# V's tiles in rows of 144 half-precision values instead of 129

**Profiler page.** The page is one execution under the profiler, slowest core; times in us unless marked ns, Lnnn a source line. Parts: engine busy times, 40 slices in busy tenths (PEclk is TensorE's granted clock), DMA queues, the critical chain, the costliest instruction groups (busy, mean ns, idle before and its releaser), DMA issues. The chain is left out here.

```text
span 2786.6 us, 83179 instructions
## 1 busy us (share of the span) xinstructions
PE 2692.4 (97%) x34176; PEld 1723.9 (62%) x34176; DVE 2343.3 (84%) x4203; ACT 2446.4 (88%) x4760; POOL 2274.3 (82%) x1919
## 2 busy tenths in 40 slices
PE   6999999999999999999999999999999999889997
PEld 3566666666666666656666666666666666656664
DVE  6888888999988998768888888898998898578775
ACT  5999999999999999889999999999999999856553
POOL 4898989999999998789899999999999999613233
PEclk9999999999999999999999999999999999999998
DMA  4222222111122222122222122221222212221210
GB/s 133 48 55 57 55 56 73 42 36 35 37 42 42 42 42 42 23 87 55 57 55 53 40 45 42 42 42 42 42 42 42 42 40 83 81 76 46 91 54 23
DMA packets 207100, 144.89 MB, mean 52 GB/s; under 512 B 157824, under 2 KB 181632, under 8 KB 206720
## 3 DMA queue, kind: packets, MB, share of 16 engines
q1 hardware_dynamic: 206720, 139.58, 20.8%
HBM read 51.20 MB, written 37.88 MB: 32 GB/s over the span
## 5 line engine op out<-in xcount | busy, mean ns | idle before, releaser
L554 POOL TENSOR_TENSOR p_l<-p_f,p_h 128x512 f16<-128x512 f32 x1536 | 1946.1, 1295 | 91.0 <-ACT p_h L628 88.2
L681 DVE TENSOR_REDUCE mx<-ps_aux 128x1 f32<-128x512 f32 x2048 | 1349.3, 681 | 298.6 <-PE ps_aux L855 291.3
L627 ACT ACTIVATE p_f<-ps_score 128x512 f32<-128x512 f32 x2048 | 1272.6, 623 | 17.6 <-PE ps_score L884 17.5
L628 ACT ACTIVATE p_h<-ps_score 128x512 f16<-128x512 f32 x2048 | 1283.5, 628 | 0.0
L909 PEld LDWEIGHTS ps_ctx<-v_hi_one_lo,p_h 128*128 128x128 f16 x16384 | 891.3, 97 | 244.9 <-POOL p_l L554 1.2
L909 PE MATMUL ps_ctx<-v_hi_one_lo,p_h 128*128 128x65 f16 (+1 forms) x16384 | 920.9, 194 | 1.1 <-POOL p_l L554 1.0
L909 PE MATMUL ps_ctx<-v_hi_one_lo,p_l 128*128 128x65 f16 x8192 | 791.3, 192 | 0.0
L883 PE MATMUL ps_score<-q_hilo,k_hihi 128*128 128x512 f16 x2048 | 776.9, 379 | 4.7 <-ACT p_h L628 3.4
L884 PE MATMUL ps_score<-q_hi_max,k_lo_one 65*128 65x512 f16 x2048 | 778.6, 380 | 0.0
L855 PE MATMUL ps_aux<-k_hihi,q_hilo 128*128 128x512 f16 x2048 | 621.7, 382 | 15.2 <-DVE xTl L760 7.2
L699 DVE TENSOR_TENSOR p_l<-p_f,p_h 128x512 f16<-128x512 f32 x512 | 538.4, 1052 | 18.6 <-ACT p_h L628 18.6
(11 more groups left out here) (186 smaller groups left out, 2155.2 us busy)
## 6 DMA issues: line engine op xcount, KB each, us to landing
v_heads<-v_new SPq DMA_DIRECT2D x64, 258.0 KB, 2.0
v_hi_one_lo<-v_heads SPq DMA_DIRECT2D x32, 516.0 KB, 6.1
heads<-ctx_n SPq DMA_DIRECT2D x128, 128.0 KB, 2.0
x_all<-heads SPq DMA_DIRECT2D x8, 2048.0 KB, 9.1
k_hihi<-hi_st SPq DMA_DIRECT2D x62, 256.0 KB, 4.4
q_hi_max<-hi_st SPq DMA_DIRECT2D x32, 256.0 KB, 3.5
k_lo_one<-lo_st SPq DMA_DIRECT2D x32, 256.0 KB, 4.3
q_hilo<-hi_st SPq DMA_DIRECT2D x31, 256.0 KB, 3.2
```

What stands on the lines that cost most here:

```text
L554: nc.gpsimd.tensor_tensor(p_l[:, r], p_f[:, r], p_h[:, r], ALU.subtract).then_inc(lo_pool, 1)
L627: nc.scalar.activation(p_f[:, r], ps_score[:, bank], ACT.Exp, scale=exp_scale)
L628: nc.scalar.activation(p_h[:, r], ps_score[:, bank], ACT.Exp, scale=exp_scale).then_inc(exp_done, 1)
L681: nc.vector.reduce_max(mx[:, blk % 2, tt, ch:ch + 1], ps_aux[:, n % SIDE], AX_X).then_inc(max_read, 1)
```

**Starting point.**

| what | value |
|---|---|
| median of three runs | 2787.41 us (2786.87 to 2787.42) |
| the profiled execution's own time | 2788.39 us |
| its span | 2786.6 us |
| TensorE matmuls busy | 2692.4 us, 97% |
| ScalarE busy | 2446.4 us, 88% |
| VectorE busy | 2343.3 us, 84% |
| GpSimd busy | 2274.3 us, 82% |
| value matmuls, first and last start | 75.3 and 2415.4 us |
| v_heads written | 64 times 258.0 KB |
| v_hi_one_lo loaded | 32 times 516.0 KB, 6.1 us from issue to landing |
| mean granted TensorE clock | 0.993 of full speed |

**Reference program.**

```python
q = jnp.einsum('bsd,dhk->bshk', x, Wq) + bq
k = jnp.einsum('bsd,dhk->bshk', x, Wk) + bk
v = jnp.einsum('bsd,dhk->bshk', x, Wv) + bv
scores = jnp.einsum('bqhk,bshk->bhqs', q, k) * scale
attn = jax.nn.softmax(scores, axis=-1)
ctx = jnp.einsum('bhqs,bshk->bqhk', attn, v)
```

**Patch.** A row of V, one head of one token, becomes 144 values wide: the high part at 0, ones at 64, zeros to 71, the low part at 72, zeros from 136 to 143. Before, it was 129 wide with the low part at 65. All buffers that hold such rows follow (v_new, v_hi_one_lo, v_heads), and two memsets fill the added columns of v_new.

```diff
-    VW = 2 * K + 1
+    V_LOW = K + 8
+    VW = V_LOW + K + 8
...
-                nc.gpsimd.tensor_tensor(v_new[:, n % 4, :, K + 1:VW], v_wide[:, n % 2].rearrange("p (h k) -> p h k", k=K),
+                nc.gpsimd.tensor_tensor(v_new[:, n % 4, :, V_LOW:V_LOW + K], v_wide[:, n % 2].rearrange("p (h k) -> p h k", k=K),
                                         v_new[:, n % 4, :, 0:K], ALU.subtract).then_inc(v_ready, 1)
...
             nc.vector.memset(v_new[:, :, :, K:K + 1], 1.0)
+            nc.vector.memset(v_new[:, :, :, K + 1:V_LOW], 0.0)
+            nc.vector.memset(v_new[:, :, :, V_LOW + K:VW], 0.0)
...
-                    v_one, v_lo = V[u][:, kt, 0:K + 1], V[u][:, kt, K + 1:VW]
+                    v_one, v_lo = V[u][:, kt, 0:K + 1], V[u][:, kt, V_LOW:V_LOW + K]
...
-    v_scratch = nc.dram_tensor("v_heads", (B, P, S // P, wqk.shape[1], wqk.shape[2] + 1), F16, kind="Internal").ap()
+    v_scratch = nc.dram_tensor("v_heads", (B, P, S // P, wqk.shape[1], wqk.shape[2] + 16), F16, kind="Internal").ap()
```

**Effect.** Run time stayed within half a per cent, down by 0.31%.

The changed kernel takes 2778.16 us (median of 7 runs, 2776.77 to 2780.63) against 2787.24 us of the kernel before on the same chip: a ratio of 0.9969, 95% interval 0.9959 to 0.9978, about 9 us faster. The profiled execution took 2779.29 us, with a span of 2777.5 us and a granted TensorE clock of 0.993, as before.

The account below looks back on a forecast made before the run. The prediction took TensorE to set the pace through the attention heads. It summed 2787.4 - 0 (saving) + 0 (additions) to 2787 us, range 2779 to 2790.

Parts of the forecast that it names:

- TensorE sets the pace in the heads: Attention heads: TensorE's key steps follow without a gap, 24576 value matmuls in all, so any saving from aligned V shows there.
- the trace of before already held the comparison: Old kernel's value product: tiles 8 and 9, eight of 24 matmuls aligned, against 10 and 11, none: no gain shown.
- 30.6 ns per matmul would stay: Value product in the heads: likeliest saving none, each matmul keeping its 30.6 ns (0.735 us over 24).
- the gain is bounded at 10 us: Value product: the rounding limit for eight matmuls, taken over 24 matmuls and 1024 pairs, allows about 10 us at most.
- at most 0.003 us: Tiles 8 and 9: most that aligning eight matmuls could be worth after rounding, in rows ending at 0.01 us.
- what is added is small: Two memsets before the first x lands, 30 bytes more per head and token in V's trips; counted as 0.
- the 0.4 us that would have cost 6 us: Opening, TensorE waiting on values: wider strides cost GpSimd's 16 low parts 0.4 us each, giving 2794 us; slower: chance 0.07.

**Why the prediction was wrong.**

The prediction was 2787 us, no change, 2779 to 2790; the kernel took 2778.16 us, ratio 0.9969 (0.9959 to 0.9978). It said that the gain was most likely zero, and that 10 us was its bound.

The main cause: TensorE now reads both parts of V from multiples of 16 bytes and is held up less often; without the low part's alignment nothing of the gain is left. Per two key steps the 24 value matmuls take 723.0 ns instead of 736.7, because only 4.7 of them, not 8.7, are followed by the next one after more than 31.9 ns. With the low part alone put back to 2 bytes past such a multiple, everything else as in the change, they took 737.0 ns and the kernel 2789.36 us: the gain is gone. The kernel before with only the other buffers moved to their new places took 2787.96 us, so the place of the weights alone does nothing.

**That TensorE sets the pace in the heads: right.** A gain of 12.2 ns in the period of two key steps, times 1024, is 12.5 us; the heads became 8.9 us shorter.

**That the trace of before already held the comparison: the step that failed.** The prediction compared key tiles 8 and 9, where eight of 24 matmuls read an aligned high part, with tiles 10 and 11, where none does, found 0.73 or 0.74 us against 0.74 us, and carried "worth nothing" over to all 24 matmuls. For the high part the reading was right: the starts to 1 ns, averaged over the heads, give 735.3 ns for tiles 8 and 9 and 735.7 for 10 and 11, and aligned in every tile, with the low part off, it is worth nothing either (737.0 ns). But the low part was misaligned in all four of those tiles (2, 4, 6 and 8 bytes past a multiple of 16), and that is the read which matters first. The high part's alignment has a value, 7.5 ns, only when the low part has it too: with the low part on a multiple of 16 bytes and the high part 2 bytes past one, the 24 matmuls took 730.5 ns and the kernel 2783.63 us. A comparison of one of two changed factors cannot bound both.

A look at other tiles would not have saved it. In tiles 7 and 15 of the kernel before the low part does start on a multiple of 16 bytes, but the high part starts 14 bytes past one, and the hold-up only moves to the next matmul. The two pairs with these tiles are even the slowest of the eight, 738.4 and 739.7 ns against 735.3 to 737.3. The mean distance from each start to the next, in ns, for the 12 matmuls of a tile (H is the high probabilities with the high part, L with the low part, l the low probabilities with the high part):

```
                            H    L    l    l    L    H    H    L    l    l    L    H   sum
before, tile 3           29.4 32.6 29.3 29.0 33.7 29.1 29.2 33.2 29.3 29.0 33.5 29.0  366.2
before, tile 7           29.3 29.2 34.2 29.0 28.6 33.5 30.0 28.1 33.7 29.2 28.6 34.0  367.2
low part put back, 3     29.2 33.3 29.1 29.2 33.6 29.1 29.2 33.7 29.2 29.2 33.5 29.1  367.5
after, tile 3            35.6 28.4 29.1 29.3 29.3 29.8 34.6 28.5 29.2 30.1 30.5 29.5  364.0
```

With the low part misaligned, as in the first and the third row, each L is the slow one. No tile of the kernel before had both parts aligned, so no row of it could show the gain. What its starts to 1 ns did show, and the prediction did not ask about, is that about one matmul in three takes 33 to 34 ns next to neighbours of 29. Tile 3 also shows that 8 bytes are not enough: its low part starts 8 bytes past a multiple of 16. In the 14 tiles whose low part starts 2 to 14 bytes past one, every L takes 32 to 35 ns.

The alignment of V is not all, however. After the change V starts alike in all 16 tiles, and still their sums lie between 359.3 and 364.1 ns (tile 3, shown above, is one of the slowest), with the long distances at different places. Nor is the gain even where the low part is aligned and the high part 2 bytes off: tiles 7 and 15 took 368.0 and 367.7 ns there, no less than with the low part off (367.5 each).

**That 30.6 ns per matmul would stay: it fell by 0.6 ns.** 736.7 / 24 is 30.7; 723.0 / 24 is 30.1. The Trainium skill, page "TensorE: Matmul & The Clock Gate", section "Wait — 56ns, not 53.3ns?", puts the distance of back-to-back matmuls, at the 2.4 GHz clock, at the columns over 2.4 GHz and about 2.5 ns more. Of the six distances behind a pair's 512-column maxima and scores two agree (215.4 to 215.9 ns here, 215.7 on the page); the other four took 218.3 to 221.1 ns. By that rule the 24 matmuls, 1552 columns, would be an estimated 707 ns. The measured 737 and 723 ns stand 30 and 16 ns above it; the 30 were there to be asked about.

**That the gain is bounded at 10 us: a mis-sized term.** The bound came from "at most 0.003 us" for eight matmuls, which distances that can be off by up to 0.01 us do not give, and it held for the high part alone. The value product alone became shorter by 13.7 ns x 1024 = 14.0 us. Of each 13.7 ns, 2.3 moved into the maximum behind it and the scores and the second maximum gave 0.8, which leaves 12.2 ns or 12.5 us; waits took back 2.8 us, and stops too short to be counted among these, of 241 to 260 ns, another 0.7 us.

**That what is added is small: right.** GpSimd's low parts in the opening took 29 ns more each, not the 0.4 us that would have cost 6 us, and the two memsets 0.41 us in all. The heads began 0.8 us later, as they did in the kernel with only the other buffers moved, which adds nothing. V's longer loads landed in 5.8 us (6.1 before).

What exactly holds a matmul up is not settled. The Trainium skill, page "SBUF — State Buffer", section "Specifications (TRN2)", gives the on-chip memory lines of 16 bytes and a penalty for each crossing to a new one. That multiples of 16 bytes matter agrees with the runs (737.0 ns with the low part 2 bytes off one, 723.0 ns on it). The number of lines is not what separates these kernels: an aligned low part of 65 values, nine lines like a misaligned one of 64, took 728.8 ns (3.3 of it for its eight columns more), and a high part off by 2 bytes touches nine lines as the aligned one does and costs 7.5 ns once the low part is aligned. The rule behind the pattern stays open.

**What to carry to other kernels.**

When many small matmuls follow each other, try a layout of what they stream in which each operand starts on a multiple of 16 bytes, all of them: here the low part alone, read by one matmul in three, took the whole gain when it was 2 bytes off. Before arguing from rows of the old kernel, list which factors the change moves and which of them vary in those rows; a factor that never varies there is not bounded by them. And look at the distances between starts one by one, not at their mean: a comb of 29, 33, 29 is a question.

**What the runs showed of the hardware that was not expected.**

The hold-ups come in a step of 4 to 6 ns, and the layout sets how many there are more than how long they are: 8.7 a pair of steps before (33.4 ns each), 5.9 with only the low part aligned (34.8 ns), 4.7 with both (34.8 ns). With all 24 matmuls at 64 aligned columns they vanish but for the first of the 24 (0.6 a pair), yet the distance does not fall to the 28.4 ns that some 64-column matmuls show after the change; it is 29.5 ns on average. Behind the first few matmuls of a pair the distances there alternate in threes, 29.2 and 30.0 ns, in step with the query tiles, though every read of V starts alike; what sets them apart no run shows. That kernel, with no column of ones and a constant in place of the sums, took 2782.9 us in its one execution, more than the changed kernel, because TensorE then waited 41.9 us on VectorE's maxima (weight loads for the maxima, 100 to 2400 us) where it had waited 19.0 us. So these heads are nearly balanced: a still shorter value product ran into another engine.
